# A 64-to-128 product as one fp32 matmul per half in place of three bf16 passes

**Profile.** How to read it: one execution, slowest core, us unless ns; L and a number is a source line. 1 busy time by engine, 2 the same in 40 slices (tenths; PEclk the granted TensorE clock), 3 DMA queues, 4 the chain that set the end, 5 groups by cost and what they waited for, 6 DMA issues and landing times. The chain is left out here.

```text
span 4698.1 us, 125868 instructions
## 1 busy us (share of the span) xinstructions
PE 4286.7 (91%) x43424; PEld 3299.4 (70%) x43424; DVE 4000.4 (85%) x7276; ACT 3567.3 (76%) x5226; POOL 3246.9 (69%) x2436
## 2 busy tenths in 40 slices
PE   7878876999999999999999999999999999999994
PEld 6767754777777777777777777777777777777762
DVE  5344478999999999999999999999999999999985
ACT  3333344888888888888888888888888888888871
POOL 2261014888888888888888888888888888888870
PEclk9965569999999999999999999999999999999995
DMA  2020000000000000000000000000000000000001
GB/s 85 0 75 15 0 0 1 3 2 2 2 2 2 2 2 2 2 2 2 2 2 2 2 2 2 2 2 2 2 2 2 2 2 2 2 2 2 2 1 36
DMA packets 54989, 31.36 MB, mean 7 GB/s; under 512 B 27942, under 2 KB 50604, under 8 KB 54828
## 3 DMA queue, kind: packets, MB, share of 16 engines
q1 hardware_dynamic: 54352, 29.37, 2.3%
q10 hardware_dynamic: 604, 1.58, 0.1%
HBM read 20.46 MB, written 10.49 MB: 7 GB/s over the span
## 5 line engine op out<-in xcount | busy, mean ns | idle before, releaser
L904 PEld LDWEIGHTS l_ps_w<-wt,big 128*128 128x128 f32 x16384 | 1907.5, 192 | 492.8 <-DVE big L1003 485.4
L941 POOL TENSOR_TENSOR big<-big 128x1024 bf16<-128x1024 f32 x1024 | 1938.9, 1893 | 333.7 <-DVE big L1003 243.1
L904 PE MATMUL l_ps_w<-wt,big 128*128 128x128 f32 x16384 | 2102.5, 282 | 41.7 <-DVE big L1003 41.7
L1019 DVE SCALAR_TENSOR_TENSOR big<-l_ps_v,b_ln,big 128x1024 f32<-128x1024 f32 x1024 | 1313.3, 1283 | 259.1 <-ACT big L956 259.1
L956 ACT ACTIVATE big<-big 128x1024 f32<-128x1024 f32 x1024 | 1082.5, 1057 | 518.6 <-DVE big L1026 518.6
L1003 DVE TENSOR_TENSOR big<-l_ps_w,big 128x256 f32<-128x256 f32 (+1 forms) x3072 | 1457.9, 500 | 4.1 <-PE l_ps_w L904 1.6
L947 POOL TENSOR_TENSOR l_gl<-big 128x512 bf16<-128x512 f32 x1024 | 1101.8, 1076 | 391.9 <-ACT big L972 391.9
L966 ACT ACTIVATE big<-l_ps_v,col 128x1024 f32<-128x1024 f32 x1024 | 1131.7, 1105 | 0.7 <-PE l_ps_v L894 0.7
L1026 DVE TENSOR_SCALAR big<-big 128x1024 f32<-128x1024 f32 x1024 | 714.6, 698 | 9.3 <-ACT big L966 9.3
L960 ACT ACTIVATE l_dist<-l_ps_e,col 128x512 f32<-128x512 f32 x1024 | 686.0, 670 | 2.2 <-PE l_ps_e L882 2.1
L972 ACT ACTIVATE big<-l_dist 128x512 f32<-128x512 f32 x1024 | 643.1, 628 | 0.1
(11 more groups left out here) (130 smaller groups left out, 3059.1 us busy)
## 6 DMA issues: line engine op xcount, KB each, us to landing
adj_parts_dram<-gru_cut SPq DMA_DIRECT2D x96, 64.0 KB, 1.7
l_e_ring<-adj_parts_dram SPq DMA_DIRECT2D x384, 16.0 KB
gru_an<-in_adj_dram SPq DMA_DIRECT2D x32, 128.0 KB, 2.3
out_dram<-x_all SPq DMA_DIRECT2D x16, 256.0 KB, 2.3
wt<-in_weights_dram ACTq DMA_DIRECT2D x1, 1088.0 KB
row<-in_rows_dram ACTq DMA_DIRECT2D x1, 384.0 KB
adj_t<-in_adjt_dram SPq DMA_DIRECT2D x4, 0.5 KB, 11.2
w<-in_w1t_dram ACTq DMA_DIRECT2D x2, 32.0 KB
```

Source lines behind the costliest of these rows:

```text
L904: last = nc.tensor.matmul(ps_w[:, side, i * P:(i + 1) * P], h[:, u, c:c + P], wt[:, W2T, :], start=True, stop=True)
L941: nc.gpsimd.tensor_tensor(zl[:, u, :], zt[:, u, :], z_upper[:, u, :], ALU.subtract).then_inc(zl_ok, 1)
L1019: nc.vector.scalar_tensor_tensor(h[:, u, :], ps_v[:, u, :], b1_ln2[:, 0:1], ex[:, u, :], ALU.add, ALU.max).then_inc(h_ok, 1)
```

**Timings so far.**

| | before |
|---|---|
| median of 3 runs | 4696.09 us (4694.37 to 4701.33) |
| span of the profiled execution | 4698.1 us |
| PE busy | 4286.7 us (91%), 43424 instructions |
| PE weight loads busy | 3299.4 us (70%) |
| VectorE (DVE) busy | 4000.4 us (85%) |
| ScalarE (ACT) busy | 3567.3 us (76%) |
| GpSimd (POOL) busy | 3246.9 us (69%) |
| granted TensorE clock, 2000 to 3000 us | 1.00 |

**Reference program.**

```
offsets = jnp.linspace(0.0, 5.0, 64)
g  = jnp.exp(coeff * (e[:, :, :, None] - offsets) ** 2)          # 64 Gaussians of each edge
h  = softplus(jnp.einsum('bijg,fg->bijf', g, W1) + b1) - LN2      # 64 -> 128
Wf = jnp.einsum('bijf,gf->bijg', h, W2) + b2                      # 128 -> 128
rf = jnp.einsum('bjd,fd->bjf', r, Wa)
y  = jnp.einsum('bjf,bijf->bif', rf, (Wf * A) * A)
y  = (softplus(y @ Wd1.T + bd1) - LN2) @ Wd2.T + bd2
```

**Modification.** Each half's product with W1 becomes one fp32 matmul on the Gaussians and on W1 as they are. GpSimd's subtraction, its buffer and its semaphore go; `first` waits for the Gaussians themselves. Two conversions of W1 ahead of all layers go too.

```diff
-                nc.vector.tensor_copy(w1_hi[:, :], w1[:, :]).then_inc(w1_hi_ok, 1)
-                dve.wait_ge(w1_hi_ok, 1)
-                nc.vector.tensor_tensor(w1_lo[:, :], w1[:, :], w1_hi[:, :], ALU.subtract)
...
                 def first(k, u):
-                    pe.wait_ge(gl_ok, k + 1)
+                    pe.wait_ge(g_ok, k + 1)
                     if is_later(k, 2):
                         pe.wait_ge(h_ok, k - 1)
                     for side in range(2):
                         half_p = slice(side * NG, (side + 1) * NG)
                         v = ps_v[:, u, side * 512:(side + 1) * 512]
-                        nc.tensor.matmul(v, w1_hi[half_p, :], g_upper[half_p, u, :], start=True, stop=False)
-                        nc.tensor.matmul(v, w1_hi[half_p, :], gl[half_p, u, :], start=False, stop=False)
-                        last = nc.tensor.matmul(v, w1_lo[half_p, :], g_upper[half_p, u, :], start=False, stop=True)
+                        last = nc.tensor.matmul(v, w1[half_p, :], gauss[half_p, u, :], start=True, stop=True)
                     last.then_inc(v_mm, 1)
...
-                    if live(GAUSS):
-                        k, u = back(b, s, GAUSS)[2], (s - GAUSS) % 2
-                        pool.wait_ge(g_ok, k + 1)
-                        if is_later(k, 2):
-                            pool.wait_ge(v_mm, k - 1)
-                        nc.gpsimd.tensor_tensor(gl[:, u, :], gauss[:, u, :], g_upper[:, u, :], ALU.subtract).then_inc(gl_ok, 1)
```

More of the change, by code:

```diff
@@ L71, in build @@
         w1 = sb("w1", [P, P])
-        w1_hi = sb("w1_hi", [P, P], BF16)
-        w1_lo = sb("w1_lo", [P, P], BF16)
         col = sb("col", [P, 10])
@@ L124, in build @@
             root_ok = cx.enter_context(nc.semaphore("root_ok"))
-            w1_hi_ok = cx.enter_context(nc.semaphore("w1_hi_ok"))
             ones_ok = cx.enter_context(nc.semaphore("ones_ok"))
@@ L828, in build @@
             z_upper = work[:, 4096:6144].bitcast(BF16).rearrange("p (u c t) -> p u c t", u=2, t=2)[:, :, :, 1]
-            g_upper = work[:, 6144:7168].bitcast(BF16).rearrange("p (u c t) -> p u c t", u=2, t=2)[:, :, :, 1]
-            gl = tmp("gl", [P, 2, 512], BF16)
             a2_half = tmp("a2_half", [P, HG * ROWS])
@@ L837, in build @@
             ps_y = cx.enter_context(nc.psum_tensor("l3_ps_y", [P, 512], F32))
-            (e_mm, sq_ok, g_ok, gl_ok, v_mm, ev_ok, cap_ok, ln_ok, h_ok, w_mm, z_ok, zl_ok, y_mm, y_half, y_ev, a2_in) = (
+            (e_mm, sq_ok, g_ok, v_mm, ev_ok, cap_ok, ln_ok, h_ok, w_mm, z_ok, zl_ok, y_mm, y_half, y_ev, a2_in) = (
                 cx.enter_context(nc.semaphore("l3_" + n))
-                for n in ("e_mm", "sq_ok", "g_ok", "gl_ok", "v_mm", "ev_ok", "cap_ok", "ln_ok", "h_ok", "w_mm", "z_ok", "zl_ok", "y_mm",
+                for n in ("e_mm", "sq_ok", "g_ok", "v_mm", "ev_ok", "cap_ok", "ln_ok", "h_ok", "w_mm", "z_ok", "zl_ok", "y_mm",
                           "y_half", "y_ev", "a2_in"))
```

**Effect.** Change in run time: +4.3%.

| | before | after |
|---|---|---|
| median | 4695.23 us (4692.32 to 4701.33, 4 runs) | 4896.38 us (4895.15 to 4904.44, 4 runs) |
| ratio | | 1.0426, 95% interval 1.0411 to 1.0441 |
| span of the profiled execution | 4698.1 us | 4893.4 us |

What follows compares the result with a forecast made beforehand. Two loops, VectorE with ScalarE and TensorE, were taken to set the last layer's 3.53 us step almost together. 0.2 us more less 0.1 hidden, x 1,024, gave 100 us at most, taken as 75: 4770 us, range 4685 to 5260.

Steps and rivals of the forecast that it cites:

- Slower, by TensorE: Last layer's step: removing GpSimd's subtraction gives next to nothing, the fp32 product lengthens TensorE's work; chance of slower 0.70.
- The two fp32 halves side by side: Product with W1: if both fp32 halves overlap as the bf16 ones do, it takes 0.86 in place of 0.65 us.
- the cases of 5250 and 5690 us: Product with W1: only the middle two of four records overlap (1.29 us, chance 0.2), or none do (1.72 us, 0.15).
- 0.2 more: Product with W1 on TensorE: fp32 takes 0.86 us in place of 0.65 for both halves, 0.1 of the increase hidden.
- About 0.1 us a step to spare: TensorE in the last layer: its gather starts about 0.1 us after the W2 product's records have streamed, its only slack.
- 25 us off the 100: Last layer: 0.1 x 1,024 = 100 us at most, taken as 75 because steps with the adjacency copy let TensorE catch up.
- The loop of VectorE and ScalarE as the strongest way to the other side: Last layer: this loop alone sets the step, TensorE has over 0.2 us to spare; 4675 us; chance of faster 0.12.
- the likeliest case, 4770 us: Whole kernel: fp32 halves run side by side, and the last layer's 1,024 steps add 75 us.

**Why the prediction was wrong in size and right in kind.**

The main cause of the measured 201 us: in seven of eight steps of the last layer TensorE's queue fills the step but for 0.02 us on average, and the fp32 product with W1 holds it for 1.06 us in place of 0.78. Those seven steps went from 3.47 to 3.74 us on average. With the subtraction and its wait gone but three bf16 passes kept, the kernel took 4704.8 us (4698.2 before, 4896.4 with fp32); so the fp32 product makes the difference, but for 7 us.

- **Slower, by TensorE: right.** The prediction said that the removed subtraction releases nobody late and is worth next to nothing, and that the fp32 product lengthens TensorE's part of the step. With fp32 kept and eight of the sixteen narrow gather matmuls taken away, far from the product, the kernel took 4753.4 us: what counts is the sum of TensorE's work, not a chain through the product.
- **The two fp32 halves side by side: right.** No row of before showed it. In the trace after, the two halves' records start 7 ns apart, and the cases of 5250 and 5690 us, in which the halves hinder each other, did not come. The Trainium skill says in "TensorEngine Tiling (Array Packing)", Key Properties, that tiles operate independently and can load weights and multiply in parallel; the trace agrees for fp32 as well, with these 7 ns.
- **"0.2 more" for the product: mis-sized, it was 0.28.** At the measured spacing of dense bf16 passes, 0.215 us, three passes stream for 0.65 us and two fp32 records of twice that for 0.86 (an estimate): 0.21 us more. The prediction had that. The rest, about 0.07, sits mostly at the first fp32 record: the next comes 0.533 us later, 0.10 more than twice 0.215, where between the first two bf16 records it is 0.238, 0.02 more than 0.215. The likely reason is the first weight load, whose record is 0.183 us long in fp32 and 0.093 in bf16; no run changed the load alone. The trace of before had such a start to show: the second record of the fp32 product with W2 comes 0.213 us behind the first, and the others follow at 0.112. Four bf16 passes in place of the fp32 matmul gave 1.02 us for the product and 4872.0 us for the kernel, 24 us less than fp32. The Trainium skill counts true fp32 as four passes through the array, in "FP8 and Floating Point Precision", TensorE Precision Notes. The trace agrees nearly: 1.02 us for four bf16 passes, 1.06 for fp32.
- **"About 0.1 us a step to spare": wrong, it was none in most steps.** This step of the sum failed most. The period of 3.53 us was read from the step just behind one with VectorE's copy of a piece of the adjacency (every eighth step has that copy), where TensorE still waits a little for GpSimd; most steps take 3.456 us. And the W2 product was put at 1.8 us by its records' durations, where it holds the queue for 1.89 us from its first matmul to the gather's. The four parts of TensorE's queue, by their starts, are 0.78 (W1) + 1.89 (W2) + 0.475 (gather) + 0.317 (spread) = 3.46 us: the whole step. Of the added 0.28 us only 0.02 on average was hidden in the seven ordinary steps.
- **25 us off the 100, because longer steps let TensorE catch up: right in kind, too small.** In the step with the copy TensorE waits for VectorE anyway. That step became shorter, 4.74 in place of 5.00 us; why by so much was not tried. Had all 1,024 steps grown by 0.266 us, it would be 272 us; the steps with the copy take off 68. By the measured terms: (7 x 0.266 - 0.263) x 128 = 205 us, against 201 measured. This error made the forecast higher than it would have been, the one above made it lower.
- **The loop of VectorE and ScalarE as the strongest way to the other side: it did not come.** For it TensorE had to have over 0.2 us to spare, and it had none. The loop is real and as long as TensorE's: with one bf16 pass in place of three, and so 0.45 us less for TensorE, the ordinary step stayed at 3.45 us. But a tie protects in one direction only. Less work on TensorE wins nothing, while almost every bit more is paid in full; I took it for a reason why more might cost little.

The time lay within the range of 4685 to 5260 us. That was luck: the range was wide because of the cases in which the halves do not overlap, and those did not come; the likeliest case, 4770 us, had 75 us for what was 201.

**What to carry to other kernels.**

Add up an engine's queue by the starts of its instructions over a whole period of the loop, the odd steps included, and not by one or two steps; the slack is what is left, and here it was nothing. Where two loops tie, judge a change by what it adds to either; what it takes from one alone gave nothing here. Three bf16 passes in place of an fp32 matmul were cheaper on TensorE (0.78 against 1.06 us for two halves of 512 columns side by side), and the subtraction that they need was free, since GpSimd had time to spare: without it the kernel was no faster.

**What the runs showed of the hardware.**

- With two thirds of the W1 passes taken away the kernel became slower, 4802.9 us against 4698.2. With three passes the granted clock was 1.00 all through the middle of the layer; with one pass it was 0.93 on average, with stretches of 0.50. One of these lasted 6.8 us and stood behind a step with the copy, in which TensorE had been idle for 0.44, 0.39 and 0.77 us; the same W2 product took 3.45 us in it, not 2.05. With three passes such a step had idle times of 0.39, 0.32 and 0.52 us, and the clock stayed at 1.00. Which idle time makes the clock fall was not tried.
- The matmuls of the two halves are issued one half after the other in program order, three and three, yet their records run in pairs: the second half's first matmul starts 10 ns after the first half's first, and 228 ns before the first half's second.
- A bf16 pass over every second element (the upper halves of fp32 words) that follows another such pass is spaced by 0.226 us, a pass over a dense buffer by 0.215; with the dense pass replaced and the subtraction gone, the kernel took 6.6 us more.
